# Four-head-type attention block on one core: the beginning reordered, partners' keys and values by transfers

## What was changed

Six things. The four token products from `nxs`, and `nxs` itself, are gone; slot 4 of `kv` is filled by two transfers of 64 partitions each (512 KB each) from slot 3, with even and odd partitions swapped. The eight dummy matmuls before the second batch's query and key products are replaced by token product 0, and two token products instead of four stand ahead of the lead stage; in it 13 of the 16 pairs have one behind them (`LEAD`), and the gate rows' product comes after pair 0. GpSimd norms the second batch instead of VectorE. GpSimd also computes the third parts of products 2 and 3 (before only those of the second batch). ScalarE's order of evacuations is written out. Two products' parts go out interleaved.

```diff
-WARM_S = 8
+LEAD = (None, 3, 4, 5, None, 6, None, 7, 8, 9, 10, 11, 12, 13, 14, 15)
-TOKENS = 2 * NT + NT // 2
+TOKENS = 2 * NT
 # sync: neighbours()
                         sp.dma_start(dst, src).then_inc(sm["kv_moved"], 16)
+                for par in range(2):
+                    sp.dma_start(kv[par::2, 4], kv[1 - par::2, 3]).then_inc(sm["kv_moved"], 16)
-            for i in range(3):
-                parts_out(i)
+            for k in range(PARTS):
+                part_out(0, k)
+                part_out(1, k)
+            part_out(2, 0)
+            part_out(3, 0)
             sp.wait_ge(qk_out[0][0], OUTS)
             load(0, 0)
-            parts_out(3)
+            for k in range(1, PARTS):
+                part_out(2, k)
+                part_out(3, k)
 # gpsimd
-            for n in range(4):
-                i = 4 + n
+            gp.wait_ge(sm["var1"], 2)
+            gp.wait_ge(sm["rstd1"], 2)
+            for t in range(QT, NT):
+                gp.tensor_scalar(xh1[:, t, :], x_sb[:, t, :], mv[:, 0, t, 0:1], rstd[:, 0, t:t + 1], ALU.subtract, ALU.mult) \
+                    .then_inc(sm["xh1_ready"], 1)
+            for i in range(2, 8):
...
-            gp.wait_ge(sm["nx_ready"], 2)
-            for par in range(2):
-                gp.tensor_copy(nxs[:, :, par::2], nxb[:, :, 1 - par::2]).then_inc(sm["nxs_ready"], 1)
...
-                    gp.wait_ge(sm["kv_moved"], 16 * 8)
+                    gp.wait_ge(sm["kv_moved"], 16 * 10)
 # scalar: the order after the first norm
+            part1(0)
+            part1(1)
+            part2(0)
+            part2(1)
+            part1(2)
+            nx1(1)
+            part1(3)
+            token(0)
+            part2(2)
+            part2(3)
+            part1(4)
+            part1(5)
+            part2(4)
+            part1(6)
+            part2(5)
+            part1(7)
+            token(1)
+            token(2)
+            part2(6)
+            part2(7)
 # vector
-            for i in range(8):
...
-                if i == 0:
-                    second_norm()
+            resid1(0)
+            resid1(1)
+            part3(0)
+            part3(1)
+            for i in range(2, 8):
+                resid1(i)
 # tensor
             transposes(1, xh1, sm["xT1"], sm["xh1_ready"], QT)
-            pe.wait_ge(sm["cb_in"], 16)
-            keep_warm(0, WARM_S)
+            pe.wait_ge(sm["wb_in"], 16)
+            token_product(0)
             for i in range(4, 8):
                 qk_product(i)
-            pe.wait_ge(sm["wb_in"], 16)
-            for j in range(4):
-                token_product(j)
-            gate_row_product()
+            token_product(1)
+            token_product(2)
+            pe.wait_ge(sm["cb_in"], 16)
...
             for i in range(4 * G):
                 lead_pair(i)
-                token_product(4 + i)
+                if LEAD[i] is not None:
+                    token_product(LEAD[i])
+                if i == 0:
+                    gate_row_product()
```

More of the change, by code:

```diff
@@ L77, in program @@
         nxb = sb("nx", [P, B, S])
-        nxs = sb("nxs", [P, B, S])
         vc = sb("vc", [P, 2, B * NG, QT, G * DH])
@@ L191, in token_bank @@
         def token_bank(j):
-            return 2 + j if j < 4 else 4 + j % 2
+            return 2 + j % 2 if j < 3 else 4 + j % 2
         def token_done(j):
@@ L200, in program @@
           grid1_out sem1_out kv_moved out_done dve_chain act_chain gp_chain tanh_c siluT silb_ready ada_mm gr_mm ga_ready gr_ready var1 rstd1 xh1_ready xT1
-          nx_ready nxs_ready qk_mm part1 resid1 part2 part3 tok_mm tok_act ones_set
+          nx_ready qk_mm part1 resid1 part2 part3 tok_mm tok_act ones_set
           primed s_ready s_max split_step m_split mt_ready mt_evac st_ready st_free a_free o_evac ot_ready o_norm o_rec
@@ L240, in _, with part_out @@
                 sp.dma_start(stk_r[HALF * half + DATA:HALF * (half + 1), :], stk_c).then_inc(sm["cst_in"], 16)
-            def parts_out(i):
+            def part_out(i, k):
                 b, n = i // 4, i % 4
@@ L248, in parts_out @@
                 runs = ((5, 1, 0), (3, 2, 0), (0, 3, 0)) if side else ((0, 3, 0), (3, 2, 1), (5, 1, 2))
[L249 to L253, removed]
+                j0, c, first = runs[k]
+                sp.wait_ge(sm[f"part{k + 1}"], i + 1)
+                src = parts_mem[:, n, first:first + (c if side else 1), b, :]
+                sp.dma_start(dst[:, j0:j0 + c, :], src if side else src.broadcast_to([P, c, S])) \
+                    .then_inc(qk_out[ty][b], 16)
+            def parts_out(i):
+                for k in range(PARTS):
+                    part_out(i, k)
             def load(u, bg):
@@ L334, in _ @@
             inv_std(0, 1e-6, QT, NT, (sm["var1"], 2), sm["rstd1"])
-            for n in range(4):
-                i = 4 + n
+            gp.wait_ge(sm["var1"], 2)
[4 more added lines that the diff above has]
+            for i in range(2, 8):
+                b, n = i // 4, i % 4
                 gp.wait_ge(sm["part2"], i + 1)
@@ L339, in _ @@
                 gp.wait_ge(sm["part3"], i)
-                gp.tensor_tensor(parts_mem[:, n, 2, 1, :], resid[i % 4], parts_mem[:, n, 1, 1, :], ALU.subtract) \
+                gp.tensor_tensor(parts_mem[:, n, 2, b, :], resid[n], parts_mem[:, n, 1, b, :], ALU.subtract) \
                     .then_inc(sm["part3"], 1)
-            gp.wait_ge(sm["nx_ready"], 2)
-            for par in range(2):
-                gp.tensor_copy(nxs[:, :, par::2], nxb[:, :, 1 - par::2]).then_inc(sm["nxs_ready"], 1)
             l5 = ls[:, :].rearrange("p (n c) -> p n c", n=5)
@@ L511, in _ @@
             act.wait_ge(sm["warmed"], 1)
[L512 to L539, removed]
@@ L541, in _, with part1 @@
-            act.wait_ge(sm["part3"], 8)
-            for j in range(NT, TOKENS):
-                act.wait_ge(sm["tok_mm"], j + 1)
[L544 to L547, removed]
-                else:
-                    t = 2 * (j - 2 * NT)
-                    act.activation(kv[:, 4, :, t:t + 2, :], src.rearrange("p (t a d) -> p a t d", t=2, a=2), ACT.Copy) \
+            def part1(i):
+                b, n = i // 4, i % 4
+                act.wait_ge(sm["qk_mm"], i + 1)
+                act.activation(parts_mem[:, n, 0, b, :], bank(4 + n), ACT.Copy, scale=SCALE if n % 2 else 1.0) \
+                    .then_inc(sm["part1"], 1)
@@ new lines, in part2, with token @@
+            def part2(i):
+                b, n = i // 4, i % 4
+                act.wait_ge(sm["resid1"], i + 1)
+                act.activation(parts_mem[:, n, 1, b, :], resid[n], ACT.Copy).then_inc(sm["part2"], 1)
+            def token(j):
+                act.wait_ge(sm["tok_mm"], j + 1)
+                bk = bank(token_bank(j))
+                if j < NT:
+                    act.activation(ql[:, :, j, :], bk[:, 0:256].rearrange("p (a d) -> p a d", a=2), ACT.Copy, scale=SCALE) \
+                        .then_inc(sm["tok_act"], 1)
+                    act.activation(vc[:, :, NG * (j // QT):NG * (j // QT + 1), j % QT, :],
+                                   bk[:, 256:512].rearrange("p (a g c) -> p a g c", a=2, g=NG), ACT.Copy) \
+                        .then_inc(sm["tok_act"], 1)
+                else:
+                    act.activation(kv[:, 1:4:2, :, j - NT, :], bk.rearrange("p (n a d) -> p n a d", n=2, a=2), ACT.Copy) \
@@ L551, in _ @@
                         .then_inc(sm["tok_act"], 1)
-                if j == 4 + WO_AT:
-                    wo_evac()
-                if j == 4 + MT_AT:
+            part1(0)
[14 more added lines that the diff above has]
+            part1(7)
@@ L555, in _ @@
+            token(1)
+            token(2)
+            part2(6)
+            part2(7)
+            for i, j in enumerate(LEAD):
+                if j is not None:
+                    token(j)
+                if i == WO_AT:
+                    act.wait_ge(sm["woT"], 1)
+                    act.activation(woT_sb, bank(7).rearrange("p (i c) -> p i c", i=4), ACT.Copy) \
+                        .then_inc(sm["woT_sb"], 1)
+                if i == MT_AT:
                     max_evac(act, 0, 0)
@@ L720, in _, with resid1 @@
             stats1(1)
[L722 to L727, removed]
-            for i in range(8):
+            def resid1(i):
                 b, n = i // 4, i % 4
@@ L733, in _, with part3 @@
                     dve.wait_ge(sm["part3"], i - 3)
-                dve.scalar_tensor_tensor(resid[i % 4], bank(4 + n), SCALE if n % 2 else 1.0, parts_mem[:, n, 0, b, :],
+                dve.scalar_tensor_tensor(resid[n], bank(4 + n), SCALE if n % 2 else 1.0, parts_mem[:, n, 0, b, :],
                                          ALU.mult, ALU.subtract).then_inc(sm["resid1"], 1)
[L736 to L740, removed]
-                if i == 0:
-                    second_norm()
+            def part3(i):
+                dve.wait_ge(sm["resid1"], i + 1)
+                dve.wait_ge(sm["part2"], i + 1)
```

(20 more changed lines are left out.)

## What the kernel has to compute

```python
ada = silu(t_emb) @ ada_w + ada_b
sh_m, sc_m, g_m, sh_f, sc_f, g_f = split(ada, 6, axis=1)
nx = _ln(x, ln1_g, ln1_b) * (1 + sc_m[:, None, :]) + sh_m[:, None, :]
o1 = _mha(nx, grid_wq, grid_wk, grid_wv, grid_wo, -abs(i - j))             # "grid": bias by distance
o2 = _mha(nx, reg_wq, reg_wk, reg_wv, reg_wo, where(abs(i - j) <= 1, 0, -1e9))   # "reg": self and neighbours
o3 = _mha(nx, ent_wq, ent_wk, ent_wv, ent_wo, where(i // 2 == j // 2, 0, -1e9))  # "ent": self and partner
o4 = _mha(nx, sem_wq, sem_wk, sem_wv, sem_wo, 0)                           # "sem": all tokens
gate = softmax(concatenate([o1, o2, o3, o4], -1) @ fus_wg + fus_bg)
fused = (gate[..., 0:1] * o1 + gate[..., 1:2] * o2 + gate[..., 2:3] * o3 + gate[..., 3:4] * o4) @ fus_wo
x = x + g_m[:, None, :] * fused
... # feed-forward, then a layer of linear attention
```

## The kernel as it stood

| what | value |
|---|---|
| time, median of 3 runs | 294.95 us (294.14 to 295.06) |
| profiled execution: its own time / its span | 292.6 / 290.7 us |
| mean granted TensorE clock | 0.994 |
| busy share of the span: PE / DVE / ACT / POOL | 93% / 81% / 66% / 33% |
| chain that ended last, by engine | PE 55%, DVE 30%, ACT 5%, SPq 4%, issue 3%, DMA 2% |
| costliest group: row maxima, DVE L749, x256 | 159.4 us, 679 ns each |
| token products, PE L1085, x64 of the form with wb and nx | 17.2 us |

### One profiled run, no edit

How to read it: one execution, slowest core, us unless ns; L and a number is a source line. 1 busy time by engine, 2 the same in 40 slices (tenths; PEclk the granted TensorE clock), 3 DMA queues, 4 the chain that set the end, 5 groups by cost and what they waited for, 6 DMA issues and landing times.

```text
span 290.7 us, 5987 instructions
## 1 busy us (share of the span) xinstructions
PE 269.4 (93%) x2220; PEld 133.2 (46%) x2221; DVE 235.6 (81%) x527; ACT 191.7 (66%) x375; POOL 95.3 (33%) x148
## 2 busy tenths in 40 slices
PE   8879998989999999999998999999999799998984
PEld 4446754533333333433332333423425666666863
DVE  3776798689999999999999999999212969887683
ACT  2576434868889878988887988888794321124522
POOL 5134111009679112123632763446300010304130
PEclk9999999799999999999999999999999999999999
DMA  7996983822202201110210110200000000000002
GB/s 242 236 291 196 367 240 92 250 100 57 56 2 59 58 13 47 55 37 22 58 55 3 58 39 21 56 2 4 2 0 2 0 0 3 0 1 2 0 0 76
DMA packets 17945, 20.38 MB, mean 70 GB/s; under 512 B 1942, under 2 KB 16858, under 8 KB 17502
## 3 DMA queue, kind: packets, MB, share of 16 engines
q1 hardware_dynamic: 17916, 19.99, 23.1%
HBM read 10.88 MB, written 6.82 MB: 61 GB/s over the span
## 4 chain that ended last, share of the span: by engine, by line
PE 55%; DVE 30%; ACT 5%; SPq 4%; issue 3%; DMA 2%; POOL 0%; DVEq 0%; ACTq 0%
DVE mneg L749 20%; PE ps L1179 14%; PE ps L1134 11%; PE ps L1085 6%; PE ps L1156 3%; SPq L284 3%; PE ps L1328 2%; DVE x_sb L854 2%; PE ps L1092 2%; PE ps L1034 2%; DMA stk<-mrow 2%; PE ps L1068 2%; PE ps L1339 2%; PE ps L1191 2%; PE ps L1269 1%
## 5 line engine op out<-in xcount | busy, mean ns | idle before, releaser
L749 DVE TENSOR_REDUCE mneg<-ps 128x1 f32<-128x512 f32 x256 | 159.4, 679 | 14.0 <-PE ps L1144 11.8
L570 ACT ACTIVATE parts<-ps 128x512 f32<-128x512 f32 x256 | 134.0, 591 | 25.5 <-PE ps L1156 12.1
L1156 PE MATMUL ps<-stk 63*128 63x512 bf16 x256 | 84.0, 388 | 1.7 <-ACT parts L570 0.7
L1134 PE MATMUL ps<-stk 60*128 60x512 bf16 x256 | 80.5, 387 | 4.7 <-DVE mneg L749 2.7
L1179 PE MATMUL ps<-parts,vb 128*32 128x512 f32 x512 | 68.0, 604 | 0.2 <-ACT oev L561 0.2
L1134 PEld LDWEIGHTS ps<-stk 60*128 60x128 bf16 x256 | 20.0, 93 | 70.3 <-DVE mneg L749 49.1
L363 POOL CAST mprt<-mneg 128x16 bf16<-128x16 f32 x16 | 3.4, 211 | 96.7 <-DVE mneg L749 71.5
L1166 PE MATMUL ps<-cb 64*128 64x64 bf16 (+1 forms) x256 | 29.4, 198 | 0.0
L1144 PE MATMUL ps<-cb 64*128 64x64 bf16 (+1 forms) x256 | 28.5, 198 | 0.0
L1156 PEld LDWEIGHTS ps<-stk 63*128 63x128 bf16 x256 | 21.2, 93 | 13.0 <-ACT parts L570 7.5
L1144 PEld LDWEIGHTS ps<-cb 64*128 64x128 bf16 x256 | 21.2, 97 | 10.9 <-issue 0.7
(11 more groups left out here) (162 smaller groups left out, 367.4 us busy)
## 6 DMA issues: line engine op xcount, KB each, us to landing
kv<-kv SPq DMA_DIRECT2D x2, 896.0 KB
stk<-qk_gk SPq DMA_DIRECT2D x16, 96.0 KB, 2.3
stk<-qk_gq SPq DMA_DIRECT2D x16, 96.0 KB, 2.3
stk<-qk_sk SPq DMA_DIRECT2D x16, 96.0 KB, 2.2
stk<-qk_sq SPq DMA_DIRECT2D x16, 96.0 KB, 2.2
stk<-mrow SPq DMA_DIRECT2D x64, 3.0 KB
wc<-pk_c SPq DMA_DIRECT2D x1, 1024.0 KB, 6.0
qk_gk<-parts SPq DMA_DIRECT2D x2, 384.0 KB, 3.9
```

The lines of the kernel that those rows point to most:

```text
L570: act.activation(a_buf[:, (4 * n + kt) % A_BUFS, h, :], bank(st_bank(n, kt, pos)), ACT.Exp) \
L749: dve.tensor_reduce(mneg[:, step % 2, r:r + 1], bank(s_bank(step, r)), AX.X, ALU.max, negate=True) \
L1134: ins = pe.matmul(dst, stk[at:at + MROW, u, 1, pair, P * q:P * (q + 1)], stk[at:at + MROW, u, 0, pair, :], start=True, stop=u % 2 == 1)
L1156: ins = pe.matmul(bank(st_bank(step, kt, pos)), stk[at:at + MROW + PARTS, u, 0, pair, P * kt:P * (kt + 1)], stk[at:at + MROW + PARTS, u, 1 ...
```

## Expected

The prediction took the transfer queue before step 1's row maxima as the bound: 1 us earlier start, 3.8 us more transfer, so 294.95 + 2.8, less a little for overlap, gives 297.5 us, range 294.3 to 299.8.

## Timing with the edit

Slower: a run takes 2.2% more time than it did.

The kernel became slower: 301.36 us (299.10 to 303.46) against 294.81 us, a ratio of 1.022 (95% interval 1.015 to 1.030). The profiled execution's span is 299.2 us against 290.7; the profiled execution of the kernel before was one of its quicker ones, so the spans lie 8.5 us apart and the medians 6.6. Medians and ratios here leave out single executions in a slower state, those over 1.5% above the fastest of their kernel.

A forecast was written before the change was run, and what follows sets the result against it.

The forecast's parts named there:

- The second one ends last: Between the scores of the first two steps, the transfer queue ends after TensorE's token products; step 1's rows land 5.15 us after issue.
- The lead stage should end about 4 us sooner: Token products between the first two steps' scores: four fewer at 1.06 us each; VectorE's row maxima limit the gain, not 5.3.
- the neighbour transfers start perhaps 1 us earlier: Transfer queue: they wait for the last token product, which would end the lead stage near 46 us, against 47.43.
- 1.05 MB at 279 GB/s is 3.8 us: Two added 512 KB transfers, ahead of the weight load and row maxima in the same queue, take 3.8 us.
- 2.8 us later, and the delay stays to the end: Rows of step 1 land at 64.6 us, 2.8 us later; later steps, full of row maxima on VectorE, keep the delay.
- The first loads start about 1 us sooner: At the kernel's start, the faster split into parts lets the first loads begin about 1 us sooner.
- The way to the other side: Small rows wait only for their own issue; most of the lead stage's 4 us comes through, about 292 us; faster: chance 0.15.

## Afterwards

### Why the prediction was wrong

The prediction was 297.5 us, range 294.3 to 299.8; it came to 301.36, outside it. The direction and the place of the loss were right. The main cause of the slowdown is that the row maxima of step 1, which TensorE needs to go on, come through one transfer queue behind the bulk transfers (the neighbours' keys and values, now the partners', and a 1 MB load of weights), and this change made that block of transfers start 3.7 us later and last 2.5 us longer. The stall ended at 68.04 us instead of 61.80, and a granted clock of 0.50 after it cost another 2.6 us.

- **"The second one ends last" (the queue, not the products): right.** With the neighbour transfers merely made to wait for the last token product in the old kernel, nothing added, the time went from 294.7 to 298.4 us.
- **"The lead stage should end about 4 us sooner" and "the neighbour transfers start perhaps 1 us earlier", with the stage's end near 46 us: wrong, and the step that failed.** The lead stage (the scores of the first two steps with token products between them) ended at 51.15 us, 1.1 us later than before, and the neighbour transfers started at 51.17 us instead of 47.43. Two things stand behind that. First, the stage stood still for weights: TensorE came to the transposes of Wo at 28.93 us, 2.3 us sooner than before, but the load of Wo was issued at 28.08 us, 1.2 us later than before. TensorE waited 2.6 us for it and then worked at half clock from about 33 to 36 us. With those weights issued ahead of step 1's stacks, and nothing else changed, the stage ended at 47.48 us, the transfers started at 47.49 us and the kernel took 296.8 us instead of 301.4. Even so the stage ended 2.5 us sooner than before, not 4. Second, the transfers now wait for the last product of the stage. Before, they started right behind the issues of step 0's rows, 3.4 us after the product they wait for; now those issues ended at 48.51 us and the queue waited 2.6 us more. The prediction saw that the transfers wait for the product that now ends the stage; it took the stage's end from the products taken away, and never checked the other things the stage waits for.
- **"1.05 MB at 279 GB/s is 3.8 us": too large for the change itself, near it elsewhere.** From the neighbours' start to the end of the stall it is 14.37 us before, 16.87 in the change, 16.93 with the partner transfers alone added to the old kernel, 17.96 with the weights ahead: 2.5 to 3.6 us. Without the partner transfers it was 14.62 us, and the changed kernel took 298.4 us instead of 301.4.
- **"2.8 us later, and the delay stays to the end": the delay stays, but a term was missing.** The prediction priced the stall, not what it does to the clock. The same work behind the stall took 5.82 us before, 8.45 after, and 7.35 to 8.37 in the four other kernels that stalled there for 3.6 to 8.3 us. The clock was 0.50 from about 63.7 to 73.8 us in the changed kernel. The Trainium skill ("TensorE: Matmul & The Clock Gate", section "HAM oscillation — how this bites in real kernels") describes a loop whose waits for transfers make the gate throttle, so that the next work starts cold; this trace agrees (0.50 when TensorE goes on at 68.04 us). Where the stall was 5.0 us, without the partner transfers, TensorE came back at 1.00, and the clock fell to 0.50 only 0.2 us later.
- **"The first loads start about 1 us sooner": wrong, but small.** They were issued at 18.89 us (before 18.52), though this profile had also begun 0.3 us late. The lead stage's first scores came at 22.60 instead of 23.96 us, by fewer products ahead of them.
- **The way to the other side (rows that don't wait for the data ahead): it fell.** The rows were issued from 61.32 us on, and TensorE went on 6.7 us later. With the rows put ahead of the bulk transfers, all four had been moved within about 1 us of the end of the last issue. The Trainium skill ("DMA: Bandwidth & Descriptors", section "Queues, rings and completion order") says that on each transfer engine descriptors are consumed in ring order; that it took 5.9 to 7.8 us from the first of the rows' issues until TensorE went on, in all kernels with the block ahead of the rows, agrees with it.

The later end of the stall and the longer work behind it account for the spans of all five kernels that stall at the rows of step 1 (profiled executions, us, each against the kernel before, with its stall's end at 61.80, 5.82 for the work and a span of 290.7):

| kernel | stall ends later by | work behind it longer by | sum | span longer by |
|---|---|---|---|---|
| the change | 6.24 | 2.63 | 8.9 | 8.5 |
| the change, weights of Wo loaded earlier | 3.65 | 2.55 | 6.2 | 5.8 |
| the change without the partner transfers | 3.64 | 1.53 | 5.2 | 4.7 |
| old kernel with the partner transfers | 4.45 | 2.49 | 6.9 | 7.3 |
| old kernel, neighbour transfers wait for the last product | 2.88 | 2.25 | 5.1 | 5.4 |

In the change the 6.24 us are 3.74 of later start and 2.50 of longer queue. In the old kernel with the partner transfers, 1.9 of the 4.45 us come from the late beginning of the profiled execution. Each row is one execution, and executions of one kernel differ by up to 4.4 us.

It isn't only that the rows stand behind the block. With the rows of step 1 moved ahead of it, the changed kernel still took 301.5 us, and 296.8 with the weights ahead too: the stall came back at the rows of step 2, 7.0 and 8.1 us long. The GpSimd norms were not tried alone; in the trace four of them took 3.63 us, where VectorE took 1.10, and the second batch's normed input started 0.33 us later (15.53 against 15.20). The queue shows what the late load of Wo stood behind: the loads of step 1's stacks, which began at 25.45 us (before 24.94) and took 2.6 us to issue (before 1.9). Which share of that the norms, the third parts on GpSimd and the order of the parts have stays open.

### What to carry to other kernels

When a small transfer that an engine waits for shares an in-order queue with bulk ones, count the queue from the first bulk issue to the small one's landing, and look at what that first issue waits for: moving a producer to the end of a stage moves the whole block. Work taken off an engine brings its later inputs due sooner; look for the next load that is needed then and whether it can be issued earlier. Where a stall of several microseconds is forecast for TensorE, add the price of the slow clock behind it from a row at that clock.

### What the runs showed of the hardware

A block of bulk transfers in front of or behind four transfers of 3 KB made the same time with the stall one step apart (296.81 and 296.79 us). The rows of later steps are issued about every 10.5 us (68.19, 78.67 and 89.14 us in the kernel before), and the block holds the queue for 10 us; neither place was harmless.

The executions of the changed kernel rank by the granted clock: 299.10 us at a mean of 0.987, 301.35 and 301.36 at 0.977, 303.46 at 0.971.

GpSimd took about 0.9 us for a 128x128 float32 subtract-and-multiply with per-partition scalars (3.63 us for four, with their gaps), against about 0.28 us on VectorE.
